# The attention output bias as a 33-row product in the projection's accumulation

## The diff under test

The bias becomes a 33-row operand: row 0 is its high part, row 32 its low part, the rest zeros. A 33 x 128 tile of ones is multiplied with it, and this product opens the accumulation in each projection bank. GpSimd's addition and its semaphore are dropped, and `residual` waits for the load of `h`. The new tiles are set up in the solve phase.

```diff
 # solve_phase
+        bo = sb("bo", [G3 + 1, M])
-                 (lora_b[:, :], ins["lora_b"]), (t.bo[:, :], ins["bo"].broadcast_to([P, M])),
+                 (lora_b[:, :], ins["lora_b"]), (bo[0:1, :], ins["bo"]), (bo[G3:G3 + 1, :], ins["bo"]),
 # scalar
+            act.wait_ge(zeroed, 2)
+            for row in (slice(0, 1), slice(G3, G3 + 1)):
+                act.activation(t.bo[row, :], bo[row, :], ACT.Copy).then_inc(high, 1)
 # gpsimd
+            po.memset(t.bo[:, :].bitcast(F32), 0.0).then_inc(zeroed, 1)
+            po.memset(t.ones[:, :].bitcast(F32), 1.0).then_inc(zeroed, 1)
...
+            po.wait_ge(high, len(splits) + 3)
+            row = slice(G3, G3 + 1)
+            po.tensor_tensor(t.bo[row, :], bo[row, :], t.bo[row, :], ALU.subtract)
 # output_phase, tensor: w(i)
+                    pe.matmul(ring.bank("w", i)[:, 0:M], t.ones[:, :], bo[:, :], start=True, stop=False)
                     mm = product(pe, ring.bank("w", i)[:, 0:M],
-                                 [(OT[:, :, kc, i * P:(i + 1) * P], wo[:, :, kc, :]) for kc in range(2)], True, True)
+                                 [(OT[:, :, kc, i * P:(i + 1) * P], wo[:, :, kc, :]) for kc in range(2)], False, True)
 # gpsimd
-            def add_bias(x):
-                po.wait_ge(h_loaded[x.par], dma_count(x))
-                po.tensor_tensor(H[:, x.par, :, :], H[:, x.par, :, :], bo[:, :].unsqueeze(1).broadcast_to([P, NT, M]),
-                                 ALU.add).then_inc(hb_made.sem, 1)
-
-            pipeline(po, [(0, spread), (0, add_bias)], peel=6)
+            pipeline(po, [(0, spread)], peel=6)
 # vector: residual(0)
-                        ve.wait_ge(hb_made.sem, hb_made.upto(x))
+                        ve.wait_ge(h_loaded[x.par], dma_count(x))
 # computation
-        t.bo, t.r1 = sb("bo", [P, M]), sb("r1", [P, 2, P])
+        t.bo, t.ones, t.r1 = parts("bo", [G3 + 1, M]), parts("ones", [G3 + 1, P]), sb("r1", [P, 2, P])
```

More of the change, by code:

```diff
@@ L1060, in solve_phase @@
         lora_b = sb("lora_b", [3 * G3, F + M])
+        bo = sb("bo", [G3 + 1, M])
+        zeroed = sem("zeroed")
         weights = sem("weights")
@@ L1227, in output_phase @@
         yy_made = Signal(sem("yy_made"), 1)
-        hb_made = Signal(sem("hb_made"), 1)
         norm_made = Signal(sem("norm_made"), 2 * NT)
```

## What the kernel has to compute

```python
h = layernorm(tok(x)) * ln_g + ln_b ; h = concatenate([h, txt], axis=1)
# attention, landmark kernel: Phi_Q (tokens x landmarks), Y from a linear solve
out = (Phi_Q @ Y) / maximum(norm, 1e-10)
h = h + (out @ Wo.T + bo)                       # bo: 256 values, drawn as noise of spread 0.1
# feed-forward: two linear layers with softmax-gated LoRA experts, relu between
h = h + ffn(layernorm(h))
```

## Baseline

| | |
|---|---|
| time, median of 3 | 1880.97 us (1880.52 to 1880.98) |
| profiled execution, own time | 1878.32 us |
| its span | 1876.7 us |
| mean granted TensorE clock | 0.962 |
| TensorE matmul busy | 1638.8 us (87%) |
| VectorE busy | 1411.1 us (75%) |
| ScalarE busy | 830.8 us (44%) |
| GpSimd busy | 428.5 us (23%) |

### Its profile

How to read it: one execution, slowest core, us unless ns; L and a number is a source line. 1 busy time by engine, 2 the same in 40 slices (tenths; PEclk the granted TensorE clock), 3 DMA queues, 4 the chain that set the end, 5 groups by cost and what they waited for, 6 DMA issues and landing times. The chain is left out here.

```text
span 1876.7 us, 37062 instructions
## 1 busy us (share of the span) xinstructions
PE 1638.8 (87%) x11116; PEld 1585.7 (84%) x11116; DVE 1411.1 (75%) x4275; ACT 830.8 (44%) x1582; POOL 428.5 (23%) x532
## 2 busy tenths in 40 slices
PE   2899999999999999995007999999999999999997
PEld 2788888888888888885007999999999999999997
DVE  3788778888778888775975777777777777777773
ACT  3467666667666667643102333333333333333322
POOL 1243333443334443332310100110011011001100
PEclk9999999999999999998558999999999999999998
DMA  3122211121211122112010110111011111101110
GB/s 91 43 64 65 63 46 53 59 63 63 63 46 52 60 63 63 50 40 93 19 55 9 52 53 26 51 51 51 26 51 51 35 42 51 51 26 51 51 34 19
DMA packets 72824, 93.47 MB, mean 50 GB/s; under 512 B 31647, under 2 KB 51169, under 8 KB 72513
## 3 DMA queue, kind: packets, MB, share of 16 engines
q1 hardware_dynamic: 71184, 91.05, 16.1%
q10 hardware_dynamic: 1584, 1.77, 0.3%
HBM read 53.41 MB, written 39.39 MB: 49 GB/s over the span
## 5 line engine op out<-in xcount | busy, mean ns | idle before, releaser
L402 PE MATMUL bank<-w,b_hid 128*128 128x284 f32 x2304 | 334.3, 299 | 7.3 <-DVE b_hid L1479 7.0
L402 PEld LDWEIGHTS bank<-w,b_hid 128*128 128x128 f32 x2304 | 311.8, 189 | 15.0 <-DVE b_hid L1479 12.9
L402 PE MATMUL bank<-b_xt,w 128*128 128x384 f32 x1536 | 317.3, 342 | 0.0
L402 PEld LDWEIGHTS bank<-b_xt,w 128*128 128x128 f32 x1536 | 267.9, 189 | 0.0
L1402 ACT ACTIVATE b_hid<-bank 128x384 fp32r<-128x384 f32 x256 | 126.0, 492 | 258.2 <-PE bank L1337 258.2
L1436 POOL TENSOR_TENSOR b_yy<-b_yl,bz 128x272 f32<-128x272 f32 x32 | 23.2, 726 | 683.9 <-DMA b_yl<-y_spill 683.9
L1479 DVE SCALAR_TENSOR_TENSOR b_hid<-bank,b_hid 128x384 fp32r<-128x384 f32 x256 | 132.5, 550 | 18.9 <-ACT b_hid L1402 18.4
L1278 PE MATMUL bank<-b_yy,b_pq 128*128 128x136 f32 x384 | 52.6, 289 | 101.2 <-DMA b_pq<-pq_spill 101.2
L1278 PEld LDWEIGHTS bank<-b_yy,b_pq 128*128 128x128 f32 x384 | 49.9, 199 | 101.4 <-DMA b_pq<-pq_spill 101.4
L815 POOL TENSOR_TENSOR a_h<-a_h,a_ln_g 128x256 f32<-128x256 f32 x64 | 45.4, 733 | 391.3 <-ACT a_h L742 391.3
L841 POOL TENSOR_TENSOR a_ks<-a_kw,a_ks 128x400 fp32r<-128x400 f32 x64 | 102.0, 1593 | 82.7 <-ACT a_ks L777 82.7
(11 more groups left out here) (219 smaller groups left out, 4033.9 us busy)
## 6 DMA issues: line engine op xcount, KB each, us to landing
a_x<-in_x SPq DMA_DIRECT2D x64, 256.0 KB, 4.2
h_spill<-a_h SPq DMA_DIRECT2D x32, 384.0 KB, 2.4
pq_spill<-a_pq SPq DMA_DIRECT2D x32, 384.0 KB, 2.4
b_pq<-pq_spill SPq DMA_DIRECT2D x32, 384.0 KB, 3.2
b_h<-h_spill SPq DMA_DIRECT2D x32, 384.0 KB, 3.7
out<-b_out SPq DMA_DIRECT2D x32, 384.0 KB, 2.6
a_h<-in_txt SPq DMA_DIRECT2D x32, 128.0 KB, 2.0
s_w<-in_w SPq DMA_DIRECT2D x1, 1136.0 KB, 9.0
```

The lines of the kernel that those rows point to most:

```text
L402: mm = pe.matmul(out, a, b, start=start and n == 0, stop=stop and n == len(passes) - 1)
```

## Expected

The prediction took TensorE to bound the output stage. To 1881.0 us it added 11.4 us for 96 new products and subtracted 2 us of waits won back, giving 1890.4 us, range 1886.5 to 1894.

## On the chip

Slower: a run takes 1.6% more time than it did.

The changed kernel takes 1912.2 us (median of 5 runs, 1909.85 to 1912.99) against 1880.97 us; the ratio is 1.0163 (95% interval 1.0149 to 1.0177). It is 31 us slower, about 0.33 us for each of the 96 new products. The forecast was 1890.4 us.

A forecast was written before the change was run, and what follows sets the result against it.

The forecast's parts named there:

- TensorE bounds the output stage at full clock: Output stage, where the change acts: TensorE busy 395.91 of 400 us at granted clock 1.00, VectorE 297.20, GpSimd 37.86.
- Fewer rows do not shorten it: Bias products on TensorE: 33 rows cost what 96 or 128 do, 0.119 us each, 11.4 us for 96.
- Nothing on the path that sets the end is taken away: Output stage: removing 32 GpSimd additions of 1.84 us gains nothing, as VectorE's residual addition never waited for GpSimd.
- The 2 us won back from TensorE's waits: Output stage: two new products after lora's give VectorE 0.24 us more; 2 of about 9 us of waits return.
- The prediction's other side: Output stage: all TensorE waits vanish (9 us) and VectorE's ramps shorten by 3 us, giving about 1880.5 us, not slower.
- The direction: Whole kernel: slower by over 0.2% at 0.90, within 0.2% at 0.07, faster by over 0.2% at 0.03.

## Review

### Why the prediction was wrong

The main cause of the slowdown: each 33-row product that adds the bias stands between products of 96 or 128 rows, and TensorE loses 0.38 us on the changes in and out, besides the 0.126 us of the product. With both new tiles 64 rows tall the kernel took 1912.05 us, with 65 rows 1875.51 us. That is 36.5 us for one row, over 96 products. With the three products of a sample put side by side, at 33 rows, it took 1885.66 us, though their number and rows were unchanged. Against this cost stood a gain of 15.9 us that was not foreseen either: GpSimd's addition had been holding up VectorE, and behind it TensorE. What the trace shows of the cost is that the weights of a 33-row product start to load with the product itself, while those of a 65-row product load 0.12 us ahead, beneath the product in front.

The Trainium skill, "TensorEngine Tiling (Array Packing)", section Key Properties, says that changing the tiling mode drains TensorE; its section Available Configurations lists modes of 128, 64 and 32 rows. If a product of up to 64 rows runs in a 64-row mode, that rule puts the step between 64 and 65 rows; the runs agree, and put 0.38 us on a change and back. No run here shows that such a product changes the mode, or that the array is empty in that time; the trace shows only the starts.

Point by point:

- TensorE bounds the output stage at full clock: right. In 400 us of it, at a granted clock of 1.00, it was busy 395.91 us before and all 400 after.
- "Fewer rows do not shorten it", one product 0.119 us, 11.4 us for 96: this is the term that failed. For a product as tall as its neighbours it is right, since 65 rows cost 12.1 us over the kernel with no bias (0.126 us each). But I took the 96-row product as proof for 33 rows, and it lies on the same side of the step as 128. The prediction had no term for the change of the row count. What the term stood for measured 12.1 + 36.5 = 48.6 us.
- "Nothing on the path that sets the end is taken away" with GpSimd's 32 additions, a term put at nothing: wrong as well. Leaving the bias out on both engines took 1863.45 us against 1879.31 us before, so the removal of the addition is worth 15.9 us. I looked for VectorE waiting for GpSimd and found none. The loss was in a duration instead: one 3-element VectorE operation lasted 1.77 us beside a 1.84 us addition, and 0.16 us otherwise. VectorE makes the low halves of the hidden layer, which TensorE needs, behind it. An addition of the same form on scratch tiles, read by nobody, brought the time back to 1880.32 us, against 1879.99 us before.
- The 2 us won back from TensorE's waits, credited to two new products behind the lora product: too small and for the wrong reason. With no product added and no addition on GpSimd, TensorE had no such waits left in 400 us. The recorded waits, 4.1 us in 400, were also only part of it: the second layer's products took 10.29 us a sample before and 9.65 after, 0.64 us less. The prediction's other side, 9 us of waits and 3 us of ramp (which adds up to 1880.4 us, not 1880.5), was nearer to the 15.9 us than its forecast.
- The sum, with measured terms: 1879.3 - 15.9 + 12.1 + 36.5 = 1912.0 us. It closes by itself, since each term is the difference of two kernels run side by side (before, no bias, 65 rows, 64 rows). The output stage alone, from its first product to the end of the profiled execution, took 897.8, 877.7, 889.2 and 927.5 us in these four: steps of -20.1, +11.5 and +38.3 us. The totals differ from that by some us because the first phase, the same in all, ended anywhere from 876.6 to 881.7 us. The two missed terms were large and of opposite sign.
- The direction was right and the size was not: 1912.2 us, where the range ended at 1894 us. That the miss was not larger is luck: the overlooked gain hid part of the overlooked cost.

The Trainium skill, "SBUF — State Buffer", section Who interferes with whom, states that a VectorE instruction with two SBUF inputs contends with a GpSimd instruction that reads SBUF, over a pair of ports that is locked exclusively; its section Terms says that the loser blocks fully. The held VectorE operations here all have two such inputs, and the trace agrees: 1.77 us beside an addition of 1.84 us in the kernel before, 1.70 beside 1.84 and 1.32 beside 1.47 with scratch additions, each ending within 0.02 us of the addition.

### What to carry to other kernels

In a full TensorE stream, make a small product taller until it is on the side of the step that its neighbours are on: here filling the two tiles up from 33 to 65 rows turned 1912 us into 1875.5 us, which is the time of the kernel before less 0.2%. The step was tried at 33, 64 and 65 rows, between products of 96 and 128 rows. Read the starts: the median length of a projection product was 280 ns with the 33-row products and 281 ns before, and did not tell. If the product has to stay small, put the small ones together (1885.66 us). Before you call an operation on GpSimd free, compare the longest with the median duration of VectorE's small operations beside it (here 1845 ns against 161 ns); this hold stood in no list of waits.

### What the runs showed of the hardware

The price of a row is a step. With 33 and with 64 rows in the bias product a sample took the same 28.01 us; with 65 rows it took 26.86 us, and the kernel 36.5 us less for 96 products. A change of the row count and back costs 0.38 us when each product stands alone (36.5 / 96), and 0.41 us by the run with the three products side by side (26.4 / 64).

GpSimd's addition of 128 x 768 took 1.84 us in place with a second operand read three times, and 1.47 us from one scratch tile to another.

It held VectorE's operations with two inputs in SBUF. Where it fell beside VectorE's low halves of the hidden layer, which read one input from a bank, nothing was held: with a 1.86 us addition from 1695.79 us in the kernel before, three of them took 0.55 us each, as elsewhere.

How much a hold on VectorE costs was far from proportional. With the short scratch addition the held operation took 1.39 us in the mean, 1.23 us beyond its own 0.16, and a sample took 0.21 us longer than with no addition. With the long one it took 1.76 us, 1.60 us beyond its own, and a sample took 0.55 us longer. Both leave about 1.0 us unnoticed, which fits a reserve of VectorE ahead of TensorE; no run measured that reserve in another way.
